# An attention and ternary feed-forward block: the first query tile takes two quads of heads per step, and the maxima of two quads are transposed together

**Trace summary.** One profiled execution on the slowest core, in us unless ns is written; L12 is line 12 of the kernel. 1 busy time (PEld: TensorE's weight loads), 2 busy tenths in 40 slices (PEclk: granted clock), 3 DMA queues, 4 the chain that ended last, 5 costly groups with the idle time before them and its releaser, 6 DMA issues.

```text
span 133.2 us, 4032 instructions; the slowest of 8 cores (131.3 to 133.2 us)
## 1 busy us (share of the span) xinstructions
PE 125.7 (94%) x1600; PEld 98.1 (74%) x1600; DVE 79.6 (60%) x265; ACT 78.9 (59%) x138; POOL 56.6 (42%) x115
## 2 busy tenths in 40 slices
PE   5979999999999999999999998899999999999992
PEld 5979878675868677787667563675987697999871
DVE  0712684457969854888589987978942475222132
ACT  4030203945599957998898927998673143946500
POOL 7410120600001937944499258965372130744330
PEclk9999988999999999999999999999999999999999
DMA  3898999999999993000000000000000000000004
GB/s 92 215 264 279 371 241 274 309 316 343 308 381 269 318 356 114 4 5 0 5 0 7 0 0 5 0 5 0 5 0 5 0 5 0 5 0 0 7 4 154
DMA packets 6322, 15.54 MB, mean 117 GB/s; under 512 B 704, under 2 KB 960, under 8 KB 6304
## 3 DMA queue, kind: packets, MB, share of 16 engines
q1 hardware_dynamic: 6304, 15.28, 36.5%
HBM read 14.76 MB, written 0.52 MB: 115 GB/s over the span
## 4 chain that ended last, share of the span: by engine, by line
PE 89%; DVE 4%; issue 3%; ACT 2%; POOL 0%; POOLq 0%; DVEq 0%
PE ps L868 15%; PE ps L788 12%; PE ps L776 11%; PE ps L801 10%; PE ps L816 9%; PE ps L882 7%; PE ps L766 6%; PE ps L847 5%; PE ps L830 5%; PE ps L752 5%; DVE ps L604 2%; PE ps L808 2%; PE ps L758 1%; ACT probs L510 1%; DVE q_sb L590 1%
## 5 line engine op out<-in xcount | busy, mean ns | idle before, releaser
L604 DVE CUSTOM_DVE_ANT_0 ps<-ps,future 128x256 f32<-128x256 f32 (+1 forms) x64 | 33.7, 591 | 7.5 <-PE ps L801 7.5
L510 ACT ACTIVATE probs<-ps 128x384 f32<-128x384 f32 (+1 forms) x32 | 20.9, 700 | 11.9 <-PE ps L816 11.8
L448 POOL TENSOR_SCALAR_AFFINE_SELECT probs<-probs 128x128 f32<-128x128 f32 (+1 forms) x48 | 14.9, 334 | 20.1 <-ACT probs L510 20.1
L788 PE MATMUL ps<-wv_sb,xT 128*128 128x256 f32 x64 | 19.0, 397 | 0.1
L776 PE MATMUL ps<-xT,wk_sb 128*128 128x256 f32 x64 | 18.0, 391 | 0.2
L816 PEld LDWEIGHTS ps<-q_sb,k_sb 32*128 32x128 f32 x384 | 12.3, 186 | 7.5 <-ACT probs L510 3.0
L816 PE MATMUL ps<-q_sb,k_sb 32*128 32x128 f32 (+1 forms) x384 | 14.3, 278 | 1.3 <-ACT probs L510 0.8
L801 PE MATMUL ps<-k_sb,q_sb 32*128 32x256 f32 (+1 forms) x128 | 14.6, 528 | 0.6 <-DVE q_sb L590 0.3
L463 POOL TENSOR_SCALAR wg_sb<-wg_sb,winv 128x688 f32<-128x688 f32 x8 | 6.6, 838 | 16.7 <-DVE winv L659 16.7
L776 PEld LDWEIGHTS ps<-xT,wk_sb 128*128 128x128 f32 x64 | 11.1, 191 | 2.9 <-issue 1.8
L788 PEld LDWEIGHTS ps<-wv_sb,xT 128*128 128x128 f32 x64 | 10.8, 194 | 3.1 <-issue 1.9
(11 more groups left out here) (83 smaller groups left out, 245.3 us busy)
## 6 DMA issues: line engine op xcount, KB each, us to landing
wg_sb<-in_wg SPq DMA_DIRECT2D x4, 688.0 KB, 15.5
wu_sb<-in_wu SPq DMA_DIRECT2D x4, 688.0 KB, 21.5
wd_sb<-in_wd SPq DMA_DIRECT2D x5, 512.0 KB, 14.6
xa<-in_xk SPq DMA_DIRECT2D x4, 256.0 KB, 6.4
wk_sb<-in_wk SPq DMA_DIRECT2D x4, 256.0 KB, 9.2
wq_sb<-in_wq SPq DMA_DIRECT2D x4, 256.0 KB, 9.5
wv_sb<-in_wv SPq DMA_DIRECT2D x2, 512.0 KB, 8.2
wo_sb<-in_wo SPq DMA_DIRECT2D x1, 1024.0 KB, 21.8
```

The costliest lines, as they stand in the source:

```text
L448: pool.affine_select(out=part, in_=part, compare_op=ALU.is_ge, fill=0.0, base=SHARE - 1, pattern=[[0, part.shape[1]], [SHARE, DIAG]], chan ...
L510: act.activation(probs[qt][t % PROBS[qt]][:, 2 * n:2 * n + 2, 0:SCOLS[qt]], pair, ACT.Exp, scale=HD ** -0.5).then_inc(exp_done[qt], 1)
L604: dve.tensor_tensor_reduce(out=part, in0=part, in1=future[:, lo:L], scale=1.0, scalar=NEG, op0=ALU.add, op1=ALU.max, accum_out=mx[e][:, qt ...
L788: i = mm(place(("v", late, n), 0, HF), xT[:, c, P * at:P * at + P], wv_sb[:, half, c, :], start=(c == 0), stop=(c == NC - 1))
```

**Timings so far.**

| What | Value |
|---|---|
| time before, median of 2 runs | 135.0 us (134.84 to 135.16) |
| the profiled execution's own time | 135.17 us |
| its span, slowest core | 133.2 us (all cores 131.3 to 133.2) |
| busy: TensorE matmul, weight load | 125.7 us, 98.1 us |
| busy: VectorE, ScalarE, GpSimd | 79.6, 78.9, 56.6 us |
| mean granted TensorE clock of the cores | 0.992 to 1.0 |

**Computes.**

```python
x = x + attention(layernorm(x), Wq, bq, Wk, bk, Wv, bv, Wo, bo)   # x: (4, 512, 512) f32
x = x + ffn(layernorm(x), w_gate, w_up, w_down)                   # inner width 1376

# attention: 32 heads of 16, causal
scores = jnp.einsum('bhqd,bhkd->bhqk', q, k) / math.sqrt(16)
att = jax.nn.softmax(jnp.where(causal, scores, -jnp.inf), axis=-1)
out = jnp.einsum('bhqk,bhkd->bhqd', att, v)          # then @ Wo.T + bo

# ffn: weights rounded to -1, 0, 1
def _bitlinear(x, w):
    scale = jnp.mean(jnp.abs(w))
    q = jnp.round(jnp.clip(w / (scale + 1e-5), -1.0, 1.0))
    return x @ (q * scale).T
out = _bitlinear(_bitlinear(h, w_gate) * _bitlinear(h, w_up), w_down)
```

**Patch.** The first query tile (`EACH[0] = 2`) takes two quads per max, score, exponential, mask and sum step. Both quads lie side by side in the same four banks (2 x 256 columns of maxima scores, 2 x 192 of scores) and their sums side by side in one bank. In both tiles the maxima of the even and the odd quad of a block go to columns of one `mx` tile and are transposed once; the subtraction then picks the quad's rows with a factor of -1 or 0 per partition. The order strings and the banks are new, and the first tile has two buffers of exponentials of double width in place of three.

```diff
@@ -35,17 +35,18 @@
 
 
 
-SEGS = (((0, 0, 0, P), (1, P, DIAG, P - DIAG)),
+SEGS = (((0, DIAG, 0, P), (1, 0, DIAG, P - DIAG)),
         ((0, 0, 0, P), (1, P, 0, P), (2, 2 * P, 0, P), (3, 3 * P, DIAG, P - DIAG)))
 SCOLS = (P + DIAG, 3 * P + DIAG)
-HOME = (2 * P, 3 * P + DIAG)
+EACH = (2, 1)
+STEPS = tuple(QUADS // n for n in EACH)
 PAIRS = 2
 
 OUTS = ((0, 0, D), (1, 0, D // 2), (1, D // 2, D // 2))
 DOWNS = (("dn", 0, 0), ("dn", 1, 0), ("dn", 1, 1))
 HALVES = 2
 HF = D // HALVES
-PROBS = (3, 4)
+PROBS = (2, 4)
 FIRST_FILL = (13, 3)
 FILL_BANK = 7
 ROUND = 1.5 * 2.0 ** 23
@@ -60,7 +61,7 @@
 
 
 COL = {n: i for i, n in enumerate(
-    [f"{x}{e}{b}" for x in "qk" for e in range(2) for b in range(BLOCKS)] + ["even", "odd", "kw"])}
+    [f"{x}{e}{b}" for x in "qk" for e in range(2) for b in range(BLOCKS)] + ["even", "odd", "kw", "less0", "less1"])}
 
 
 
@@ -115,38 +116,36 @@
     def upper(letter, qt=qt):
         return letter.upper() if qt else letter
 
-    quads = range(QUADS)
-    PE_KINDS |= {upper("m"): [("max", qt, t) for t in quads], upper("r"): [("row", qt, t) for t in quads],
-                 upper("s"): [("score", qt, t) for t in quads], upper("u"): [("sums", qt, t) for t in quads],
+    steps = range(STEPS[qt])
+    PE_KINDS |= {upper("m"): [("max", qt, t) for t in steps], upper("r"): [("row", qt, n) for n in range(BLOCKS)],
+                 upper("s"): [("score", qt, t) for t in steps], upper("u"): [("sums", qt, t) for t in steps],
                  upper("o"): [("wo", qt, c) for c in range(NC)]}
     DVE_KINDS |= {upper("q"): [("q", qt, n) for n in range(BLOCKS)], upper("v"): [("v", qt, n) for n in range(NT)],
-                  upper("m"): [("max", qt, t) for t in quads], upper("r"): [("row", qt, t) for t in quads],
+                  upper("m"): [("max", qt, t) for t in steps], upper("r"): [("row", qt, t) for t in steps],
                   upper("j"): [("join", qt, n, what) for n in range(BLOCKS) for what in JOIN]}
     ACT_KINDS |= {upper("k"): [("k", qt, n) for n in range(BLOCKS)],
-                  "xy"[qt]: [("exp", qt, t, n) for t in quads for n in range(PAIRS)],
+                  "xy"[qt]: [("exp", qt, t, n) for t in steps for n in range(PAIRS)],
                   upper("e"): [("even", qt, n) for n in range(BLOCKS)]}
-    POOL_KINDS |= {upper("x"): [("mask", qt, t, n) for t in quads for n in range(PAIRS)],
+    POOL_KINDS |= {upper("x"): [("mask", qt, t, n) for t in steps for n in range(PAIRS)],
                    upper("d"): [("divide", qt, n) for n in range(BLOCKS)]}
 
 PE_ORDER = (
-    'XXXXqkqqkvqkkvvvkqqqvkmvqvkvXXkqVrqqqsKVmVKKKVQrQQQsMMkkqkKqqkqvKvmQvQKKRvmuQrVwQVrVVmmvVkwkkksvrvsV'
-    'usrVvumQVQQQsuumrQKQQQKsrusKKwRSMKKSKKRMuUUuMVRVVoooSVRoSMSURMSUUxRMUSgROSgOUUgdOOggdxgddgggdgdgeefe'
-    'defgfedefddedefefeffefff')
+    'XXXXqqqkkkkvqkvkvkvvkmvXvXvqqqqKQrQqqKQKQKqqsMQQQKKkkVKQuMVKVkVkwVVqmqVVkqkkqmkKwKRvvQKQQMKVQVrVVvvM'
+    'SvvsvRvMSVVrVVmSSurssUMuUuKKRQKKSowooQoQSQUMUxUMggRUSSgOUUdOdOdOdggxddggggggffeefdgdfedefeffdeeeedfe'
+    'feff')
 DVE_ORDER = (
-    'aannqvaannmvqrqmrVQMMqmvRmrwQrVmmwrjjjjvrmQVjjmrQjrjjjRwMRjjMjjJjJMjRJJVRbMcRMJJJRlMJJJRJJppJJJJbclp'
-    'pppppppppyyy')
+    'aannqaanvnmvqrQqMQMVwjjmVqmwRRjMVrQvMjRvRMrVmrjjjjMJJjRjRjjjjjJjwbQJcMlJJJMJRRpJJpJJJpJJJbclpppppppp'
+    'pyyy')
 ACT_ORDER = (
-    'XXkXXxxkaKxxakaaaKaeaatxxkxxxxaaeaxxaaexaxxxKyytyyKeEtttyyyytyEytyyEhtyytgiyygEggithitigtgigggiiigtg'
-    'itgiii')
+    'XXkkXXaKxxaaaeKaakatakttKtaayyxxatyyayyyeyxxxxeEateatyKyytEyhtgEgtiyyiyygtEigthgigitiggitgigiggiii')
 POOL_ORDER = (
-    'ppppxxhGGhxxGxxxxGGxGGxdxGxxGxGXxGTXXXdxdbdTGXXGzGXXGDGXXXXTXTXDiDXXDziiiTiiTiiiiii')
+    'ppppxxhGGGGGGGGbGhXXGdGxXxXxdxXxxGXGGdGdTGXXzTXXTXDXiXDiXXXDDTTziiTiiiiiiii')
 
 
 PE_BANKS = (
-    '0 1 0 1 2 0 3 4 1567 2 1 5 2 6 3467 1 3456 7 0 0134 2567 0134 2 5 6 7 0123 4 5 0123 7 5 0 6 1 2356 '
-    '0147 2 3 5 6 0167 4 0167 4 0156 7 4 0156 2 0145 7 6 0123 4 5 7 0123 4 6 0145 2 3 0145 2367 0 1245 3 '
-    '1267 3 4 0 1 2345 6 7 1 2345 0 2367 0145 2367 0 1 2345 0167 2 3 0 1 4567 2 0134 5 6 7 0123 4 5 0 1 2 '
-    '0 3 4 5 4 1 0 3 4 1 5 0 ')
+    '0 1 0 1 2 3 4 0156 7 2 3 0 1 2 5 2367 0145 2 3 6 7 0 1245 1 2 3 1457 0 1456 7 2 3 1 0 2456 3 2 4567 '
+    '0123 4 0156 7 0123 4567 0 1 2345 0167 0123 4 5 0167 2345 0 1267 3 4 1 2 0 5 3467 0 1 1234 6 0127 5 6 '
+    '0 1234 6 7 0 1 2345 0167 2 3 0 1 4 0 1 2 3 2 0 1 2 0 1 3 5 ')
 
 
 def plan(order, kinds):
@@ -182,7 +181,7 @@
         xT = sb("xT", [P, NC, L], F32)
         xr = sb("xr", [P, QT, D], F32)
         v_aug = sb("v_aug", [P, NT, H // 2, 3 * HD], F32)
-        late_probs = [sb(f"probs1_{s}", [P, QH, HOME[1]], F32) for s in range(PROBS[1] - 1)]
+        late_probs = [sb(f"probs1_{s}", [P, QH, SCOLS[1]], F32) for s in range(PROBS[1] - 1)]
         aT = sb("aT", [P, BLOCKS, LQ], F32)
         num = [[sb(f"num{qt}_{s}", [P, P], F32) for s in range(2)] for qt in range(QT)]
         den = [[sb(f"den{qt}_{s}", [P, P], F32) for s in range(2)] for qt in range(QT)]
@@ -221,7 +220,7 @@
         (xa,), (wo_sb,), n = region([("xa", [P, NT, D], F32)], [("wo_sb", [P, NC, D], F32)])
         hold("xa_then_wo", n)
         (wv_sb,), last_probs, n = region([("wv_sb", [P, HALVES, NC, HF], F32)],
-                                         [(f"probs1_{PROBS[1] - 1}", [P, QH, HOME[1]], F32)])
+                                         [(f"probs1_{PROBS[1] - 1}", [P, QH, SCOLS[1]], F32)])
         hold("wv_then_probs", n)
         (wq_sb, wk_sb), (x2h, x2l, ih, il), n = region(
             [("wq_sb", [P, BLOCKS, D], F32), ("wk_sb", [P, BLOCKS, D], F32)],
@@ -232,7 +231,7 @@
                                        [("tu", [P, NC, I], F16), ("td", [P, NI, D], F16)])
         hold("wg_then_ternary", max(n, 2 * (NC * I + NI * D)))
         early_probs, late, n = region(
-            [(f"probs0_{s}", [P, QH, HOME[0]], F32) for s in range(PROBS[0])],
+            [(f"probs0_{s}", [P, QH, EACH[0] * SCOLS[0]], F32) for s in range(PROBS[0])],
             [("x2n", [P, QT, D], F32)] + [(f"{x}{s}", [P, 2, P], F32) for x in ("gate_s", "inter") for s in range(2)])
         hold("probs_then_ffn", max(n, 4 * (QT * D + 8 * P)))
         x2n, gate_s, inter = late[0], late[1:3], late[3:]
@@ -442,11 +441,16 @@
             def mask(qt, t, n):
                 g.wait_ge(exp_done[qt], PAIRS * t + n + 1)
                 load = probs[qt][t % PROBS[qt]][:, 2 * n:2 * n + 2, :]
-                parts = [load.rearrange("p h (s c) -> p (h s) c", c=P)[:, :, 0:DIAG]] if qt == 0 else \
-                    [load[:, :, at:at + DIAG] for _, at, _, _ in SEGS[1][2:]]
-                for part in parts:
+                if qt == 0:
+                    part = load.rearrange("p h (i c) -> p (h i) c", i=2)[:, :, 0:2 * DIAG].rearrange("p n (s c) -> p n s c", s=2)
                     pool.affine_select(out=part, in_=part, compare_op=ALU.is_ge, fill=0.0, base=SHARE - 1,
-                                       pattern=[[0, part.shape[1]], [SHARE, DIAG]],
+                                       pattern=[[0, 4], [0, 2], [SHARE, DIAG]],
+                                       channel_multiplier=-1).then_inc(probs_masked[qt], 1)
+                    return
+                for _, at, _, _ in SEGS[1][2:]:
+                    part = load[:, :, at:at + DIAG]
+                    pool.affine_select(out=part, in_=part, compare_op=ALU.is_ge, fill=0.0, base=SHARE - 1,
+                                       pattern=[[0, 2], [SHARE, DIAG]],
                                        channel_multiplier=-1).then_inc(probs_masked[qt], 1)
 
             def divide(qt, blk):
@@ -501,19 +505,20 @@
 
             def exps(qt, t, n):
                 one, two = BANKS[("score", qt, t)][2 * n:2 * n + 2]
-                pair = ps[:, one:two + 1:two - one, 0:SCOLS[qt]]
+                cols = EACH[qt] * SCOLS[qt]
+                pair = ps[:, one:two + 1:two - one, 0:cols]
                 a.wait_ge(scores_ready[qt], t + 1)
                 if n == 0 and qt == 1 and t == PROBS[1] - 1:
                     a.wait_ge(v_ps[1], NT)
                 if n == 0:
                     wait(a, sums_done[qt], t - PROBS[qt] + 1)
-                act.activation(probs[qt][t % PROBS[qt]][:, 2 * n:2 * n + 2, 0:SCOLS[qt]], pair, ACT.Exp, scale=HD ** -0.5).then_inc(exp_done[qt], 1)
+                act.activation(probs[qt][t % PROBS[qt]][:, 2 * n:2 * n + 2, 0:cols], pair, ACT.Exp, scale=HD ** -0.5).then_inc(exp_done[qt], 1)
 
             def even_heads(qt, blk):
-                a.wait_ge(sums_done[qt], 2 * blk + 1)
+                a.wait_ge(sums_done[qt], (blk if qt == 0 else 2 * blk) + 1)
                 wait(a, aT_ready[qt], blk - 1)
                 for dst, rows in ((num, "even"), (den, "odd")):
-                    act.activation(dst[qt][blk % 2][:], place(("sums", qt, 2 * blk), 0, P), ACT.Copy,
+                    act.activation(dst[qt][blk % 2][:], place(("sums", qt, blk if qt == 0 else 2 * blk), 0, P), ACT.Copy,
```

(103 more changed lines are left out.)

**Outcome.** The edit saved 2.0% of the run time.

The changed kernel takes 132.5 us, median of 11 runs (131.8 to 133.5), against 135.3 us for the kernel before, median of 10. The ratio is 0.980 (95% interval 0.977 to 0.983), a gain of 2.7 us. The profiled execution took 132.31 us with a span of 130.4 us on its slowest core (all cores 128.3 to 130.4). Its granted clock was 0.992 there, as on the slowest core of before, so the clock explains nothing. Ratios and differences leave disturbed runs out.

What follows compares the result with a forecast made beforehand. The prediction took TensorE to bound the kernel, busy 94% of the span with 89% of the chain of waits. From 135.0 us it took 3.8 us of gain and added 1.2 us of waits: 132.4 us, range 130.4 to 135.2 us.

Steps and rivals of the forecast that it cites:

- 3.8 us of work off TensorE: On TensorE, busy 94% of the span: fewer transposes and joined small matmuls were to give a gross gain of 3.8 us.
- 1.2 us given back in waits: Mainly late in the second tile: transposes wait for eight reductions, costing 1.2 us, about the idle time already there.
- the fixed costs of ScalarE and GpSimd: Larger exponentials and masks save fixed costs on these engines, claimed off the path; no gain counted for them.
- The transposes: Eight of the sixteen transposes of maxima on TensorE removed, 0.26 us each on the chain, together 2.1 us.
- Joining the steps: First tile's runs of small score and sum matmuls joined, four pairs of each: 1.7 us gained.
- a pair of scores: First tile: two score runs of 16 at 0.67 us each become one of 32 at 1.05 us, gaining 0.29 us.
- a pair of sums: First tile: two sum runs of 16 at 0.47 us each become one of 32 at 0.80 us, gaining 0.14 us.
- held banks of the first tile: First-tile pairs hold four banks longer; stalls there, on top of second-tile waits returning the whole gain, would give 136 us.

**Why the prediction was right, and which of its terms were not.**

The forecast was 132.4 us with a range of 130.4 to 135.2 us; 132.5 us was measured. The forecast put 3.8 us of work off TensorE, 1.2 us given back in waits. The measured work was 3.5 to 3.9 us less, but hardly one of the terms behind that sum had its size.

The main cause of the gain is that TensorE, which works 94% of the span, has less to do: on the slowest core its busy time fell by 3.5 us, from 125.7 to 122.2 us, while its idle time grew by 0.7 us. That step of the forecast was right, and so, as far as the scatter lets one see, was the step that the fixed costs of ScalarE and GpSimd lie off the path. With the exponentials and masks cut back into the sizes of before, the kernel kept a ratio of 0.985 to the kernel before, against 0.980; a share of the gain up to 1.6 us isn't excluded by that.

Where the work went can be counted in the two traces. TensorE overlaps its matmuls, so each is counted here from the end of the one ahead of it, or from its own start if that is later, to its own end. "Tiled" steps are maxima, scores and sums, small matmuls on a quarter of the array's rows or columns each; projections and transposes use the whole array. Core 0, granted clock 1.000 in both:

| TensorE's time, us | Before | After | Less by |
|---|---|---|---|
| all of it | 124.13 | 120.20 | 3.93 |
| first tile's maxima steps (8, then 4) | 5.36 | 4.35 | 1.01 |
| first tile's score steps (8, then 4) | 5.04 | 4.35 | 0.69 |
| first tile's sums steps (8, then 4) | 3.53 | 3.05 | 0.48 |
| second tile's tiled steps (24 in both) | 23.83 | 24.17 | -0.35 |
| transposes of maxima (16, then 8) at 0.11 us | 1.76 | 0.88 | 0.88 |
| what the first whole-array matmul behind a tiled run takes above its usual time (23 times, then 17) | 4.18 | 3.02 | 1.16 |

The six lines below the first make 3.87 of the 3.93 us (the last digits are rounded). On the other cores the tiled steps together are 1.7 to 2.0 us less, and the last line 1.1 to 1.2 us less.

**The transposes were mis-sized.** They were put at 0.26 us each, 2.1 us for eight. Sixteen transposes added to the changed kernel cost 1.3 us, 0.08 us each, so the eight are worth 0.65 us (0.9 us by the 0.11 us that most of them take on the chain). The forecast had read one of the four longest of fifteen. A transpose is 0.26 us long on the chain where it stands right behind a tiled run of small matmuls, and the difference belongs to the change, not to the transpose.

**The changes from tiled runs to whole-array matmuls were left out.** With sixteen whole-array transposes put inside the first tile's score and sums runs, with every step left in its place, the kernel took 5.5 us more, 0.34 us each where 0.08 us is the price beside other whole-array matmuls. The traces show the two parts of the 0.26 us between them: the transpose takes 0.26 us and not 0.11 us, and the step that it interrupts starts anew, which costs about 0.1 us. Between whole steps, only the first part is to be counted. A sums step of the second tile took 0.90 us behind a whole-array matmul and 0.90 us behind a maxima or score step too (0.77 us behind another sums step), so coming back costs no more than any start of another kind of step. The way out costs 0.18 us on average: 0.20 us at a projection, 0.15 us at a transpose. The order of before has 23 such ways out, that of after 17, and in the traces these are 4.2 and 3.0 us. That is 1.2 us of gain, a real term but not the largest. The Trainium skill, page "TensorEngine Tiling (Array Packing)", section "Key Properties", says that a change of tiling mode drains TensorE. The traces agree: 0.63 us for the first pair of projection matmuls behind a tiled run, 0.43 us for any other.

**Joining the steps** was forecast at 1.7 us, from score steps of 0.67 us and sums steps of 0.47 us. Many score steps of before took 0.60 us, so a pair of scores gave 0.17 us and not 0.29 us, a pair of sums 0.12 us where 0.14 us was forecast, together 1.2 us. Maxima steps, which the forecast did not count, gave 0.25 us a pair, 1.0 us. So the double steps gave 2.2 us, the largest term. It lies in the starts of steps: in the first tile of before, the first matmul takes 0.41 of the 0.64 us of a maxima step, 0.30 of the 0.60 us of a score step and 0.23 of the 0.47 us of a sums step, and a double step has one start in place of two. Against it the second tile's steps, which were not joined but stand in a new order, took 0.35 us more. This is counted in the traces; no run joined the steps alone. How much of the six fewer ways out is due to double steps, and how much to the new order around them, was not separated; a double step has to be placed anew, and both came in one change.

**The waits came to about half the expected size, and in another place.** 1.2 us was to be lost, the idle time of the late second tile, where a transpose now waits for eight reductions. Over the whole span idle time grew by 0.7 us on the slowest core, 0.4 us by the median of the cores. Late in the second tile it fell, from 1.4 to 0.4 us between 80 and 100 us. It rose between 60 and 70 us, from 0.2 to 1.4 us, where a double maxima step of the first tile holds four banks for about 3 us of reductions, and a score step must wait 1.1 us for four banks: two of them are freed by those reductions and two by an exponential of the score step ahead, within 0.05 us of each other. And the new order makes four cores wait 0.4 to 0.8 us for key weights. The forecast had named held banks of the first tile, but gave them no size of their own. That bank holding makes the wait is read from the timeline; no kernel was run that frees the banks.

So of the forecast's terms the transposes (2.1 us for 0.9), the score pairs (1.2 us for 0.7) and the waits (1.2 us for 0.7) were too large, and maxima pairs (1.0 us) and ways out of tiled runs (1.2 us) were missing. That the sum still came out near is luck of the sum, not a merit of its terms.

**What to carry to other kernels.**

Where small tiled matmuls and whole-array matmuls share TensorE, count the ways out of tiled runs and the starts of steps as well as the instructions: here one way out cost 0.18 us where a transpose took 0.11 us, and joining two maxima steps gave 0.25 us although no matmul was dropped. Price a small instruction by its pieces on the chain in all its places, and look at what stands ahead of the long ones before taking one as its cost. A step that holds banks for two units at once frees time on TensorE and asks for it back where the next four-bank step stands.

**What the runs showed of the hardware.**

At a granted clock of 1.000, the first whole-array matmul behind a tiled run takes 0.18 us longer than its usual time (mean of the 23 in the kernel before): 0.41 us for 0.22 us in a projection of 256 columns, 0.26 us for 0.11 us in a transpose. Going back costs a step nothing extra, but a step cut in its middle starts anew, about 0.1 us. A start costs the same behind another kind of tiled step as behind a whole-array matmul: the second tile's sums steps took 0.90 us behind either, 0.77 us behind another sums step.

Row groups work at the same time: a maxima step of four heads took 1.07 us, and each half of it, two heads, took 1.04 to 1.06 us. With three such steps cut in halves the kernel took 3.5 us more than with them whole. The Trainium skill, page "TensorE: Matmul & The Clock Gate", section "Part 3: Packing small matmuls — row/col tiling", says that small matmuls on different tiles of the array run at the same time; the halves that save nothing agree.
